# Attention and quantised FFN block: the maxima as two products of 32 rows beside a score product, operands in two slots

**Trace summary.** The page is one execution under the profiler, slowest core; times in us unless marked ns, Lnnn a source line. Parts: engine busy times, 40 slices in busy tenths (PEclk is TensorE's granted clock), DMA queues, the critical chain, the costliest instruction groups (busy, mean ns, idle before and its releaser), DMA issues.

```text
span 955.2 us, 13961 instructions
## 1 busy us (share of the span) xinstructions
PE 857.3 (90%) x4954; PEld 339.9 (36%) x4954; DVE 771.5 (81%) x1020; ACT 662.8 (69%) x1321; POOL 358.5 (38%) x389
## 2 busy tenths in 40 slices
PE   5599899999999998999899998999899999999743
PEld 3243233333334432343334433343333433443323
DVE  6598998798988789787988789787989789872354
ACT  6028687778677786778678786778678786878620
POOL 2002223143633347153533347153433345224644
PEclk9659999999899999999999999999999999999975
DMA  3901100220112000310112000310210000000000
GB/s 132 261 1 63 61 13 24 96 65 18 35 34 101 23 24 24 107 39 23 48 43 101 24 24 23 115 39 8 53 35 13 12 24 23 1 2 23 1 11 12
DMA packets 33229, 42.54 MB, mean 45 GB/s; under 512 B 3908, under 2 KB 18696, under 8 KB 33160
## 3 DMA queue, kind: packets, MB, share of 16 engines
q1 hardware_dynamic: 33160, 41.65, 15.0%
HBM read 22.24 MB, written 18.87 MB: 43 GB/s over the span
## 4 chain that ended last, share of the span: by engine, by line
PE 66%; DVE 18%; ACT 7%; issue 5%; POOL 3%; DMA 1%; SPq 0%; POOLq 0%; ACTq 0%; DVEq 0%
PE ring L494 26%; PE o_ps L401 21%; DVE nm L1123 10%; PE ring L401 10%; ACT prob L808 6%; PE ring L398 5%; PE mx L457 4%; DVE gc L1225 1%; DVE tg L1227 1%; ACT osb L659 1%; DMA kparts<-prob 1%; POOL th L961 1%; POOL uc L959 1%; DMA kop<-kparts 0%; DVE nmhl L1132 0%
## 5 line engine op out<-in xcount | busy, mean ns | idle before, releaser
L1123 DVE TENSOR_REDUCE nm<-mx 128x1 f32<-128x1024 f32 x512 | 612.6, 1214 | 114.6 <-PE mx L457 112.3
L808 ACT ACTIVATE prob<-ring 128x512 f32<-128x512 f32 x1024 | 547.3, 601 | 142.3 <-PE ring L494 141.1
L457 PE MATMUL mx<-kop,qop 62*128 62x512 f32 x1024 | 413.0, 476 | 33.0 <-DVE nm L1123 23.1
L494 PE MATMUL ring<-qop,kop 64*128 64x512 f32 x1024 | 404.9, 464 | 21.7 <-ACT prob L808 19.4
L494 PEld LDWEIGHTS ring<-qop,kop 64*128 64x128 f32 x1024 | 171.3, 188 | 325.0 <-ACT prob L808 249.5
L401 PE MATMUL o_ps<-prob,vst 128*9 128x512 f32 x2048 | 274.7, 609 | 0.0
L457 PEld LDWEIGHTS mx<-kop,qop 62*128 62x128 f32 x1024 | 172.3, 194 | 71.1 <-DVE nm L1123 58.6
L946 POOL TENSOR_TENSOR attn<-nsb,rden 128x128 f32<-128x128 f32 x32 | 13.4, 420 | 155.4 <-DVE rden L1138 155.4
L401 PEld LDWEIGHTS o_ps<-prob,vst 128*9 128x9 f32 x2048 | 30.4, 88 | 71.5 <-issue 37.3
L867 POOL TENSOR_TENSOR prs<-pve,negpow 128x4 f32<-128x4 f32 x6 | 6.1, 1017 | 98.9 <-DVE pve L1088 98.9
L860 POOL TENSOR_TENSOR parts<-raw,parts 128x512 f32<-128x512 f32 x12 | 15.3, 1274 | 70.9 <-DVE parts L1095 70.9
(11 more groups left out here) (163 smaller groups left out, 730.4 us busy)
## 6 DMA issues: line engine op xcount, KB each, us to landing
qop<-qparts SPq DMA_DIRECT2D x64, 128.0 KB, 3.9
kop<-kparts SPq DMA_DIRECT2D x32, 256.0 KB, 3.9
kparts<-parts SPq DMA_DIRECT2D x14, 512.0 KB, 3.7
qparts<-parts SPq DMA_DIRECT2D x14, 512.0 KB, 4.2
xin<-in_L_attn_x SPq DMA_DIRECT2D x8, 256.0 KB, 3.3
qop<-shift SPq DMA_DIRECT2D x128, 4.0 KB
xres<-in_L_attn_x SPq DMA_DIRECT2D x8, 256.0 KB, 2.9
out<-res SPq DMA_DIRECT2D x7, 256.0 KB, 3.9
```

The costliest lines, as they stand in the source:

```text
L457: last = nc.tensor.matmul(mxbank(("mx", u))[:, half * 512:(half + 1) * 512], qop[rows, 2 * g + v, q * P:(q + 1) * P].bitcast(F32R), kop[ro ...
L494: nc.tensor.matmul(free(("st", i, kt, idx))[:, :], kop[at:at + SROWS, 2 * g + r // 2, kt * P:(kt + 1) * P].bitcast(F32R), qop[at:at + SROW ...
L808: nc.scalar.activation(prob[:, kt % 2, ORDER[idx], :], ps[:, :], ACT.Exp, scale=SCALE).then_inc(s_emp, 1)
L1123: v.tensor_reduce(nm[:, j % 2, col:col + 1], mxbank(("mx", u))[:, :], AX_X, ALU.max, negate=True).then_inc(s_mxe, 1)
```

**Old kernel.**

| what | value |
|---|---|
| time, median of 3 | 955.92 us (955.76 to 958.38) |
| profiled execution, its own time | 956.87 us |
| its span | 955.2 us, granted clock 0.942 |
| PE busy | 857.3 us, 90% |
| DVE busy | 771.5 us, 81% |
| ACT busy | 662.8 us, 69% |
| POOL busy | 358.5 us, 38% |
| packets on the transfer queue | 41.65 MB, 15.0% of 16 engines' span |

**Reference program.**

```python
h = layernorm(x) * (1 + ca) + sa                 # x is (4, 1024, 128)
q, k, v = heads(h @ Wq.T), heads(h @ Wk.T + bk), heads(h @ Wv.T)   # 16 heads of 8
scores = einsum('bhqd,bhkd->bhqk', q, k) * 8 ** -0.5
x = x + ga * (merge(softmax(scores) @ v) @ Wo.T + bo)
h = layernorm(x) * (1 + cb) + sb
gate, y = fp4_linear(h, w_gate), fp4_linear(h, w_up)      # inner width 352, blocks of 16
x = x + gb * fp4_linear(silu(gate) * y, w_down)
# fp4: per block of 16, scale = max|x| / 6, x / scale to the FP4 grid, times scale
```

**Modification.** Each unit of the maxima becomes two products of 32 rows (without the rows that were zero) that lie in two quarters of the array, one for each half of the keys, both issued behind one score product in the other 64 rows. Their operands are arrays of their own, `kmx` and `qmx`. The order of a turn becomes: two scores (one in each half of the array), the value products of the turn before, then score, unit, side work 0, score, unit, side work 1. `kop` and `qop` hold two steps instead of four, and keys are loaded again for each step. Side work is placed at other turns, and the multiplication by MAGIC of the quantisation moves from VectorE to GpSimd for all chunks but the last.

```diff
-ORDER = (0, 2, 1, 3)
+ORDER = (2, 3, 0, 1)
...
-        kop = sb("kop", [P, NH // 2, S])
-        qop = sb("qop", [P, NH // 2, CH])
+        kop = sb("kop", [P, 2, 2, S])
+        qop = sb("qop", [P, 2, 2, CH])
+        kmx = sb("kmx", [P, 2, 2, CH])
+        qmx = sb("qmx", [P, 2, 2, CH])
...
-                places = ((2, 3, 0), (2, 4, 0), (2, 6, 0), (3, 0, 0))
+                places = ((2, 2, 1), (2, 4, 1), (2, 6, 1), (3, 0, 1))
                 if here in places:
                     return ("gate", c - 1, places.index(here))
-                places = ((2, 2, 1), (2, 5, 1), (2, 7, 0), (3, 2, 1))
+                places = ((2, 3, 1), (2, 5, 1), (2, 7, 1), (3, 1, 1))
...
+            def load_maxima(j):
+
+                n, c, start = j % 2, j // NG, j // NG // 2 * S
                 for a in range(2):
+                    for e in range(2):
+                        at = slice(HALF * a + ROWS * e, HALF * a + ROWS * (e + 1))
+                        sp.dma_start(qmx[at, n], rows_of(qparts_d, j, a, slice(c * CH, (c + 1) * CH))).then_inc(s_mo[n], 16)
+                        sp.dma_start(kmx[at, n], rows_of(kparts_d, j, a, slice(start + e * CH, start + (e + 1) * CH))).then_inc(s_mo[n], 16)
+
+            def load_scores(j):
+
+                n, c, start = j % 2, j // NG, j // NG // 2 * S
                 for a in range(2):
+                    at = slice(HALF * a, HALF * a + ROWS)
+                    sp.dma_start(kop[at, n], rows_of(kparts_d, j, a, slice(start, start + S))).then_inc(s_op[n], 16)
+                    sp.dma_start(qop[at, n], rows_of(qparts_d, j, a, slice(c * CH, (c + 1) * CH))).then_inc(s_op[n], 16)
...
-            def mx(u, half):
+            def mx(u):
                 j, a, v, q = unit(u)
+                n = j % 2
+                if u % 16 == 0:
+
+                    pe.wait_ge(s_mo[n], 128 * (j // 2 + 1))
+                ps = mxfree(("mx", u))
+                for e in range(2):
+                    rows = slice(HALF * a + ROWS * e, HALF * a + ROWS * (e + 1))
+                    last = nc.tensor.matmul(ps[:, e * 512:(e + 1) * 512], qmx[rows, n, v, q * P:(q + 1) * P].bitcast(F32R),
+                                            kmx[rows, n, v, :].bitcast(F32R), start=True, stop=True)
+                last.then_inc(s_mxf, 1)
...
                     for idx in range(NR):
                         scores(i, kt, idx)
-                        if ahead < TK:
-                            mx(2 * ahead + idx // 2, idx % 2)
                         if idx == 1:
-                            if misc(i, kt, 0):
-                                others(misc(i, kt, 0))
-                    if kt > 0:
-                        weighted(i, kt - 1)
-                    elif i > 0:
-                        weighted(i - 1, KT - 1)
-                    if misc(i, kt, 1):
-                        others(misc(i, kt, 1))
+                            if kt > 0:
+                                weighted(i, kt - 1)
+                            elif i > 0:
+                                weighted(i - 1, KT - 1)
+                        if idx >= 2:
+                            if ahead < TK:
+                                mx(2 * ahead + idx - 2)
+                            if misc(i, kt, idx - 2):
+                                others(misc(i, kt, idx - 2))
...
-                        if idx % 2 == 1 and misc(i, kt, idx // 2):
-                            others(misc(i, kt, idx // 2))
+                        if kt == 0 and idx == NR - 1 and i > 0:
+                            o_out(i - 1)
+                        if idx >= 2 and misc(i, kt, idx - 2):
+                            others(misc(i, kt, idx - 2))
...
+            def h_step(t, n):
+                el = quarter(t)
+                pool.wait_ge(s_hex, n)
+                ts(hmg[:, el], hex_[:, el], MAGIC, MAGIC, ALU.mult, ALU.max).then_inc(s_hmg, 1)
```

More of the change, by code:

```diff
@@ L18 @@
 ROWS = 4 * HD
-MROWS = HALF - 2
-SHIFT = MROWS
+SHIFT = HALF - 2
 SROWS = HALF
@@ L192, in adaln_block @@
         s_kw, s_qw = sem("k_written"), sem("q_written")
-        s_kq = [sem(f"kq_in{n}") for n in range(NG)]
-        s_sh = [sem(f"shift_in{n}") for n in range(NG)]
+        s_op = [sem(f"kq_in{n}") for n in range(2)]
+        s_mo = [sem(f"kq_max_in{n}") for n in range(2)]
+        s_sh = [sem(f"shift_in{n}") for n in range(2)]
         s_nmh, s_nml = sem("max_upper"), sem("max_lower")
@@ L224, in misc @@
             if c + 2 < NCH:
-                places = ((0, 4, 0), (0, 6, 0), (0, 7, 0), (1, 0, 0)) if c == 0 else ((0, 0, 1), (0, 3, 0), (0, 5, 1), (0, 7, 0))
+                places = ((0, 4, 0), (0, 6, 0), (0, 7, 0), (1, 0, 0)) if c == 0 else ((0, 0, 1), (0, 1, 1), (0, 3, 1), (0, 7, 1))
                 if here in places:
@@ L230, in misc @@
             if c >= 1:
-                for key, when in (("T1", (0, 4, 1)), ("O", (0, 6, 0)), ("T2", (2, 0, 1))):
+                for key, when in (("T1", (0, 4, 1)), ("O", (0, 6, 1)), ("T2", (2, 1, 1))):
                     if here == when:
                         return (key, c - 1)
-                places = ((2, 3, 0), (2, 4, 0), (2, 6, 0), (3, 0, 0))
+                places = ((2, 2, 1), (2, 4, 1), (2, 6, 1), (3, 0, 1))
                 if here in places:
                     return ("gate", c - 1, places.index(here))
-                places = ((2, 2, 1), (2, 5, 1), (2, 7, 0), (3, 2, 1))
+                places = ((2, 3, 1), (2, 5, 1), (2, 7, 1), (3, 1, 1))
                 if here in places:
@@ L240, in misc @@
             if c >= 2:
-                places = ((1, 3, 0), (1, 4, 0), (1, 6, 0))
+                places = ((1, 3, 1), (1, 4, 1), (1, 6, 1))
                 if here in places:
                     return ("hT", c - 2, places.index(here))
-                if here == (1, 7, 0):
+                if here == (1, 7, 1):
                     return ("down", c - 2)
@@ L259, in adaln_block @@
                     RN[("st", i, kt, idx)] = len(RN)
[L260 to L264, removed]
+                    if idx >= 2:
+                        if 8 * i + kt + LEAD < TK:
+                            MN[("mx", 2 * (8 * i + kt + LEAD) + idx - 2)] = len(MN)
+                        if misc(i, kt, idx - 2):
+                            RN[misc(i, kt, idx - 2)] = len(RN)
         for key in ([("N", STEPS - 1), ("T1", LAST), ("O", LAST), ("hT", LAST - 1, 0), ("hT", LAST - 1, 1), ("hT", LAST - 1, 2),
@@ L306, in write_parts, with rows_of @@
                     sp.dma_start(view[:, :, cols].rearrange("s p t -> p s t"), src).then_inc(written, 16)
-            def load_k(g, b):
-                for a in range(2):
-                    rows = kparts_d.rearrange("s (d h) t -> (s d) h t", h=NH)[:, NR * g + a:NR * g + NR:2, b * S:(b + 1) * S]
-                    sp.dma_start(kop[HALF * a:HALF * a + ROWS, 2 * g:2 * g + 2], rows).then_inc(s_kq[g], 16)
-            def load_q(g, c):
+            def rows_of(parts, j, a, cols):
+                g = j % NG
+                return parts.rearrange("s (d h) t -> (s d) h t", h=NH)[:, NR * g + a:NR * g + NR:2, cols]
+            def load_maxima(j):
+                n, c, start = j % 2, j // NG, j // NG // 2 * S
+                for a in range(2):
+                    for e in range(2):
[4 more added lines that the diff above has]
+                n, c, start = j % 2, j // NG, j // NG // 2 * S
                 for a in range(2):
-                    rows = qparts_d.rearrange("s (d h) t -> (s d) h t", h=NH)[:, NR * g + a:NR * g + NR:2, c * CH:(c + 1) * CH]
-                    sp.dma_start(qop[HALF * a:HALF * a + ROWS, 2 * g:2 * g + 2], rows).then_inc(s_kq[g], 16)
+                    at = slice(HALF * a, HALF * a + ROWS)
+                    sp.dma_start(kop[at, n], rows_of(kparts_d, j, a, slice(start, start + S))).then_inc(s_op[n], 16)
+                    sp.dma_start(qop[at, n], rows_of(qparts_d, j, a, slice(c * CH, (c + 1) * CH))).then_inc(s_op[n], 16)
             def write_shift(j):
-                g = j % NG
                 sp.wait_ge(s_emp, RN[("nmT", j)] + 1)
@@ L324, in write_shift @@
                         at, first = HALF * a + SHIFT + n, 16 * n + 8 * a
-                        sp.dma_start(qop[at:at + 1, 2 * g:2 * g + 2].rearrange("p v (q t) -> p (v q) t", t=P),
-                                     shift[first:first + 8, :]).then_inc(s_sh[g], 16)
+                        sp.dma_start(qop[at:at + 1, j % 2].rearrange("p v (q t) -> p (v q) t", t=P),
+                                     shift[first:first + 8, :]).then_inc(s_sh[j % 2], 16)
             write_parts(0, 1, kparts_d, (s_lod, 1), s_kw)
@@ L331, in _ @@
             write_parts(1, 1, kparts_d, (s_lod, 3), s_kw)
+            sp.wait_ge(s_qw, 32)
+            sp.wait_ge(s_kw, 64)
+            load_maxima(0)
+            load_maxima(1)
             sp.wait_ge(s_fill, 5)
[L333 to L339, removed]
+            load_scores(0)
+            load_scores(1)
             write_parts(1, 0, qparts_d, (s_lo, 1), s_qw)
@@ L350, in _ @@
```

(105 more changed lines are left out.)

**Forecast.** The prediction took VectorE's work of 2.8 us a turn as the floor, but expected 3.1 us with waits and side work: 0.25 us less over 244 turns, 60 us saved, giving 897 us, between 865 and 940.

**Effect.** Slower: a run takes 19.2% more time than it did.

The kernel after takes 1,140.81 us (median; 1,135.76 to 1,144.25) against 956.5 us: 1.1919 times the time of before, with a 95% interval of 1.1859 to 1.1979. The forecast was 897 us. The profiled execution took 1,135.76 us, span 1,134.0 us.

A forecast was written before the change was run, and what follows sets the result against it.

The forecast's parts named there:

- The change takes one of the four slots out, about 0.3 us a turn: TensorE's turn in the loop: one of four slots of a score and a half unit goes, saving about 0.3 us.
- each unit runs beside one score: TensorE's turn: each unit overlaps one score, two scores share the first slot; together about 0.3 us a turn saved.
- The rival named in the prediction: Loop: quarters don't overlap the score, or value products delay scores and maxima; 0.35 us a turn more, 980 us; slower 0.12.
- VectorE's work: VectorE in the loop: without the MAGIC products its work falls to about 2.8 us a turn.
- the extra loads: Transfer queues, 17% busy: loads lying a step ahead should cost nothing.
- 3.1 us a turn from the rest: Whole turn of the loop: expected 3.1 us, 0.25 less than before over 244 turns, saving 60 us.
- VectorE's 2.8 us for the floor: Loop: VectorE's 2.8 us bounds a turn; reaching it over 244 turns would save over 100 us, which was not expected.

**Why the prediction was wrong.**

**The main cause.** The change put products of 32 rows (the maxima: a unit is the two products that one reduction of VectorE reads) beside products of 64 rows (the scores), and in these traces they don't overlap. A unit and the score in front of it, and the next score behind it, then stand alone, 0.43 us apart at the full clock, where pairs of 64-row products had followed each other in about 0.3 us. That alone, put into the kernel before by cutting its maxima products from 62 rows to 32 with nothing else changed, took it from 957 to 2,122 us, the larger part of that at the lower clock. Taken out of the changed kernel, by 64-row maxima products in the same places, it took 1,141 us to 953.1 us. With the same 32-row products and the same loads, but both units of a turn issued together so that equal sizes stand together, it took 972.9 us. So the mix of sizes, with the lower clock that went with it, makes the whole of the loss; order of the turn, side work and loads together don't slow the kernel.

The Trainium skill, "TensorEngine Tiling (Array Packing)", Key Properties, says: "Mode switching requires drain", and means by it a change of the tiling, not only of the tile. The traces agree: in the kernel after, a score and a unit start 0.43 us apart on either side of such a change. Where equal sizes in different rows have their buffers free, they start within 0.01 us of each other (526.40 and 526.41 us in the run with 64-row maxima).

**"The change takes one of the four slots out, about 0.3 us a turn", since "each unit runs beside one score": this step failed.** Before, a turn had four slots of a score and half a unit side by side; the prediction made them three, two scores in one and a score with a whole unit in each of two. It counted a score and a unit in other rows as one slot, because the trace before shows scores and maxima products at the same time. But there the sizes were 64 and 62 rows, which do overlap; 64 and 32 don't. The turn went from four slots with overlap to one pair of scores and four single places, 0.43 us each, and from 3.31 to 3.76 us at the full clock: 115 us over 256 turns. The order also puts each unit in the same rows as the score behind it. With the maxima at 64 rows, where unit and score do overlap, two scores and two units still took 0.90 us, and not 2 x 0.3.

**The clock was not in the sum.** From 61 to 255 us the changed kernel ran at a granted clock of 0.50, and a turn took 5.79 us: 68 us more. Before, the clock rose near 69 us, shortly after the loop began. The runs tie the stretch to the single places: the kernel before with 32-row maxima had a mean of 0.559 over 2,120 us, and the changed kernel with 64-row maxima had 1.00 from 105 us on. But single places alone don't fix the level: the changed kernel ran the same order at 1.00 from 260 us to the end of the loop. Since TensorE was busy in nearly all of the low stretch by the profile (120.00 of 120 us from 85 to 205 us), its busy share gave no warning. What lifts the clock wasn't tried, and stays open.

**The rival named in the prediction was the right one, too small and too unlikely.** It said that the quarters might not overlap with the score, or that the value products might hold the rest back, at 980 us, with a chance of 0.12 for slower altogether. Its 0.35 us a turn was added to the 3.1 us hoped for; measured were 3.76 us, 0.66 more, and the clock on top. Nothing in the trace of before had products of 64 and of 32 rows side by side, so the main term of the forecast rested on a pair that no row showed.

**What was right: VectorE's work, and the extra loads.** VectorE's work in a turn fell from 2.87 us (433.19 us busy in 500, 151 turns) to 2.70 us (359.27 us, 133 turns), forecast 2.8. Bytes on the transfer queue went from 41.65 to 83.61 MB, and in the loop of the changed kernel no wait of TensorE is put down to a transfer. The changed kernel with 64-row maxima still moved 75.21 MB and took 953.1 us. A cost of the loads by themselves wasn't measured.

**"3.1 us a turn from the rest" was too low.** Without the mix of sizes the turn was 3.23 us, so the new order and the moved side work, with 64-row maxima, gave 0.08 us a turn instead of 0.25. The prediction took VectorE's 2.8 us for the floor, though TensorE was busy 95% in its own rows. The chain that ended last lies on TensorE instead (from 505 to 535 us of that run): value products 32.2%, scores 29.5%, maxima products 10.9% and side products (8.5% and 7.3%), with 8.0% for exponentials. In that run the two scores that share the first slot of a turn take 0.61 us up to the value products (527.89 to 528.50), not 0.3, and the transposes of side work before them 0.59 us more (from 527.30). That run also began its loop 12.5 us later than the kernel before, so about 941 us would be left without that (an estimate from 953.1), still 44 us above the forecast.

**What to carry to other kernels.**

Before products of different shapes are packed side by side in the array, look in a trace for a pair of exactly those sizes that starts together; an overlap of 64 rows with 62 says nothing of 64 with 32. Fewer rows were no saving here: padding the 32-row products with zero rows to the neighbour's 64 was worth 188 us (1,141 to 953 us). Look also at which product shares rows with the one behind it. And where equal sizes stand together, as with four quarters behind the two scores, see whether all of their output buffers are free by then: with two buffers that order took 973 us, and the second unit waited for a reduction.

**What the runs showed of the hardware that was not expected.**

- 32-row products overlap with each other (two or four in one place of 0.43 us) and 64-row products overlap with each other, but not one with the other. The places in the kernel after also begin with their own weight load in the open: the load of 0.18 us starts at the same time as its product (562.85 us, 563.28 us), where in the kernel before it could start 0.23 us ahead (400.32 and 400.55 us).
- The clock can stay at its lower level with TensorE busy all the time: 0.50 for 194 us in the changed kernel, a mean of 0.559 for 2,120 us in the kernel before with 32-row maxima. A place takes 0.72 us there, and 0.43 us at the full clock. The changed kernel then ran the same order at 1.00 for over 800 us; what decides between the two stays open.
